# Attention stage rebuilt: two query blocks per weight slice, three groups projected ahead, and half of the out projection moved into the block products

**Profile.** How to read it: one execution, slowest core, us unless ns; L and a number is a source line. 1 busy time by engine, 2 the same in 40 slices (tenths; PEclk the granted TensorE clock), 3 DMA queues, 4 the chain that set the end, 5 groups by cost and what they waited for, 6 DMA issues and landing times.

```text
span 3365.4 us, 53019 instructions; the slowest of 8 cores (3346.2 to 3365.4 us)
## 1 busy us (share of the span) xinstructions
PE 3192.7 (95%) x17024; PEld 1536.6 (46%) x17024; DVE 2263.0 (67%) x3365; ACT 930.4 (28%) x1654; POOL 556.0 (17%) x489
## 2 busy tenths in 40 slices
PE   3889989999969999999999999999999999999997
PEld 1345545555524444444444444444444444444443
DVE  4578767666517765676677677878757766766677
ACT  2467767567601111110111011022111101110111
POOL 0222203122100000002101201322100030012026
PEclk9999999999989999999999999999999999999998
DMA  9999999997792223225222524877432252244258
GB/s 223 148 145 175 143 191 120 138 126 108 119 177 80 87 99 124 87 88 188 88 88 105 171 88 121 242 263 259 179 113 88 88 188 88 88 131 142 85 184 285
DMA packets 285273, 475.59 MB, mean 141 GB/s; under 512 B 83152, under 2 KB 230736, under 8 KB 242384
## 3 DMA queue, kind: packets, MB, share of 16 engines
q0 software_dynamic: 177552, 285.26, 37.6%
q1 hardware_dynamic: 107456, 186.94, 21.2%
HBM read 361.05 MB, written 75.50 MB: 130 GB/s over the span
## 4 chain that ended last, share of the span: by engine, by line
PE 84%; DMA 4%; SPq 3%; DVE 3%; issue 2%; ACT 2%; POOL 1%; DVEq 0%; POOLq 0%; ACTq 0%
PE bk L513 66%; PE pj L427 12%; PE pv L479 2%; PE ptp L463 2%; SPq L1276 2%; DMA x<-x 1%; SPq L1228 1%; PE scw L447 1%; DMA qa<-x 1%; DMA acc<-acc_scr 1%; DMA s_scr<-srow 1%; DVE sc L700 0%; ACT p L1066 0%; DMA wring<-wq 0%; DVE x L665 0%
## 5 line engine op out<-in xcount | busy, mean ns | idle before, releaser
L513 PE MATMUL bk<-xb,wqd 128*128 128x512 bf16 x3072 | 704.5, 379 | 0.0
L1127 ACT ACTIVATE dh<-bk 128x512 f32<-128x512 f32 x192 | 114.5, 596 | 1379.6 <-PE bk L513 1379.4
L513 PE MATMUL bk<-xb,wp 128*128 128x512 bf16 x2048 | 483.6, 379 | 0.0
L513 PEld LDWEIGHTS bk<-xb,wqd 128*128 128x128 bf16 x3072 | 300.6, 98 | 362.5
L513 PE MATMUL bk<-xb,wr 128*128 128x512 bf16 x2048 | 464.4, 379 | 0.9 <-DVE dh L857 0.9
L513 PE MATMUL bk<-fb,wqd 128*128 128x512 bf16 x1536 | 353.9, 380 | 6.9 <-DVE acc L852 6.8
L427 PE MATMUL pj<-xn2T,wring 128*128 128x512 bf16 x1344 | 318.0, 382 | 2.7 <-DVE t L677 2.2
L513 PEld LDWEIGHTS bk<-xb,wr 128*128 128x128 bf16 x2048 | 200.3, 98 | 242.8 <-issue 1.4
L513 PEld LDWEIGHTS bk<-xb,wp 128*128 128x128 bf16 x2048 | 200.4, 98 | 241.7
L1441 POOL DMA_DIRECT2D wr<-wgu x128 | 68.7, 537 | 1311.2 <-PE bk L513 1297.0
L700 DVE TENSOR_REDUCE sc<-scw 128x1 f32<-128x640 f32 x256 | 209.3, 818 | 112.0 <-PE scw L455 96.0
(11 more groups left out here) (96 smaller groups left out, 3631.7 us busy)
## 6 DMA issues: line engine op xcount, KB each, us to landing
wr<-wgu POOLq DMA_DIRECT2D x128, 1024.0 KB, 5.0
wr<-wd POOLq DMA_DIRECT2D x64, 1024.0 KB, 5.2
wring<-wq POOLq DMA_DIRECT2D x32, 1024.0 KB, 13.7
wring<-wo POOLq DMA_DIRECT2D x32, 1024.0 KB, 11.6
acc_scr<-acc SPq DMA_DIRECT2D x32, 1024.0 KB, 5.4
acc<-acc_scr SPq DMA_DIRECT2D x32, 1024.0 KB, 9.8
x<-x SPq DMA_DIRECT2D x16, 1024.0 KB, 10.4
s_scr<-srow SPq DMA_DIRECT2D x64, 256.0 KB, 7.5
```

The lines of the kernel that those rows point to most:

```text
L513: ins = pe.matmul(ps[:], left[:, k, :], right(u, blk, k), start=(start and k == 0), stop=(k == 7), skip_group_check=True)
L1127: s.activation(dh[u % 3][:, 0, :], x_bank(u)[:], AF.Copy, bias=0.0, scale=1.0).then_inc(x1_done, 1)
```

**Old kernel.**

| | us |
|---|---|
| median of three runs | 3545.53 |
| the three runs | 3376.74, 3545.53, 3855.25 |
| the profiled execution's own time | 3367.03 |
| its span on the slowest core | 3365.4 |
| TensorE busy | 3192.7 (95% of the span) |
| VectorE busy | 2263.0 (67%) |
| ScalarE busy | 930.4 (28%) |
| GpSimd busy | 556.0 (17%) |

**Computes.**

```python
xn = layernorm(x)                            # x: 1 x 16384 x 2048
# s = attention(xn): 16 heads of 128, 4 key/value heads, window of 512
xa = xn * rsqrt(mean(xn * xn) + EPS) * ln_w
q, k, v = xa @ wq, xa @ wk, xa @ wv          # 2048 -> 2048, 512, 512
q, k = rotate(q, cos, sin), rotate(k, cos, sin)
# a query sees the keys of its own and the 512 positions before it
scores = where(valid, q @ k.T / sqrt(128), min)
s = (softmax(scores) @ v) @ wo               # 2048 -> 2048
# f = ffn(xn): int8 weights, 2048 -> 8192 -> 2048
f = ((silu((xn @ w_gate) * s_gate) * ((xn @ w_up) * s_up)) @ w_down) * s_down
y = x + s * silu(f)
```

**Change tried.**

- Query blocks go in pairs: task n alternates between the two blocks of a pair for each head, so a slice of `wq` is loaded once for two blocks (16 slice loads instead of 32). The rotated queries live in a ring of 8 tiles.
- Twelve chunks, with the keys and values of three groups, come before the first attention step instead of eight chunks and two groups. TensorE transposes these twelve chunks by an identity, and ScalarE evicts them; the last eight still go through the DMA transpose. The value projection is done in tiles of 256 columns.
- The weighing by `ln_w` moves to GpSimd, and the scaling that ScalarE did moves to VectorE (`normed`).
- The 62 other query tiles, the keys and values of the last two groups, and 28 tiles of the out projection of blocks 0 and 1 are spread over the 256 steps by positions; 4 tiles are held for the last steps. Head outputs of blocks 0 and 1 are stored to DRAM and loaded back.
- The out projection of blocks 2 and 3 becomes 8 units of seven block products ("O" units) at the head of the FFN's sequence, in place of 32 tiles of 16 matmuls. Their input sums are made half by GpSimd in late attention steps and half by VectorE after the last head.
- The mask of the first block is split in a part of up to 512 columns and the two edges.

```diff
+def task_of(b, h):
+    return 32 * (b // 2) + 2 * h + b % 2
...
+def q_tiles(pair, j):
+    return [("Q", 2 * pair + i + 1, h) for h in (2 * j, 2 * j + 1) for i in range(2)]
+
+
+def o_tiles(j):
+    return [("O", i, c) for c in (2 * j, 2 * j + 1) for i in range(2)]
+
+
+def v_tiles(g, hf):
+    return [("V", g, 2 * c + hf) for c in range(4)]
+
+
+def k_tiles(c):
+    return [("K", g, j) for g in (3, 4) for j in (2 * c, 2 * c + 1)]
+
+
+def ahead_tiles():
+    out = []
+    for ch in range(NPRO):
+        if ch >= 4:
+            out.append(("K", ch // 4 - 1, ch % 4))
+        out += [("V", ch // 4, 2 * (ch % 4)), ("V", ch // 4, 2 * (ch % 4) + 1)]
+    return out + [("K", 2, c) for c in range(4)] + q_tiles(0, 0)[:2]
+
+
+def stream_segments():
+
+    seg = [(0, 4, q_tiles(0, 0)[2:]), (4, 14, q_tiles(0, 1))]
+    seg += [(14 + 14.3 * (j - 2), 14 + 14.3 * (j - 1), q_tiles(0, j)) for j in range(2, 8)]
+    seg += [(46, 58, v_tiles(3, 0)), (73, 79, v_tiles(4, 0)), (86, 92, v_tiles(3, 1)),
+            (92, 98, v_tiles(4, 1))]
+    seg += [(103, 119, k_tiles(0) + k_tiles(1)), (119, 127.5, q_tiles(1, 0))]
+    seg += [(127.5, 138, q_tiles(1, 1))]
+    seg += [(138 + 15 * (j - 2), 138 + 15 * (j - 1), q_tiles(1, j)) for j in range(2, 8)]
+    o = sum((o_tiles(j) for j in range(7)), [])
+    seg += [(144, 230, o[:16]), (230, 256, o[16:])]
+    return seg
+
...
     for p in range(2):
         for c in range(4):
...
+SUMS = ((3, 6, 4, ALU.subtract), (0, 4, 1, ALU.add), (2, 5, 1, ALU.subtract),
+        (5, 5, 4, ALU.add), (6, 6, 1, ALU.add))
 
 
...
+        def transposed_chunk(ch):
+            xn2_ready(pe, ch)
+            if ch == 0:
+                pe.wait_ge(idn_landed, 16)
+            if ch >= 2:
+                pe.wait_ge(xT_evicted, 2 * (ch - 1))
+            for hf in range(2):
+                for k in range(8):
+                    ins = pe.transpose(tt[2 * (ch % 2) + hf][:, k, :],
+                                       xn2_sb[ch % 2][:, 128 * (8 * hf + k):128 * (8 * hf + k + 1)],
+                                       idn_sb[:])
+                    if k == 7:
+                        ins.then_inc(tp_done, 1)
+
...
+            w = wslot[slot_of(SLICE[slice_key(TILES[t])])]
+            if kind == "V":
+                for k in range(16):
+                    ins = pe.matmul(ps[:, 0:256],
+                                    xn2T[g % 4][:, k, 128 * (j // 2):128 * (j // 2 + 1)],
+                                    w[:, 256 * k:256 * (k + 1)], start=(k == 0), stop=(k == 15))
+                    if k == 15:
+                        ins.then_inc(tile_done, 1)
+                return
             for k in range(8 * half, 8 * half + 8):
...
-                pe.matmul(sc[:, 0:512], idn_sb[:], m0_sb[:, qc, 0:512], start=False, stop=True)
-                pe.matmul(sc[:, 512:640], idn_sb[:], m0_sb[:, qc, 512:640],
-                          start=False, stop=True).then_inc(score_done, 1)
-            else:
-                pe.matmul(sc[:, 0:128], idn_sb[:], edge_sb[:, 0:128], start=False, stop=True)
-                pe.matmul(sc[:, 512:640], idn_sb[:], edge_sb[:, 128:256],
-                          start=False, stop=True).then_inc(score_done, 1)
+                pe.matmul(sc[:, 0:512 - 128 * qc], idn_sb[:], halo_sb[:, 0:512 - 128 * qc],
+                          start=False, stop=False)
+            pe.matmul(sc[:, 0:128], idn_sb[:], edge_sb[:, 0:128], start=False, stop=True)
+            pe.matmul(sc[:, 512:640], idn_sb[:], edge_sb[:, 128:256],
...
@@ -483,11 +663,16 @@
                 if c == 4:
                     ins.then_inc(pv_done, 1)
 
-        for t in range(len(AHEAD)):
-            tile_half(t, 0)
-            tile_half(t, 1)
-        for n in range(NS + 4):
-            halves = HALVES[n] if n < NS else []
+        for t, tile in enumerate(AHEAD):
+            kind, g, j = tile
+            if kind == "V" and g == 0 and j % 2 == 0:
+                transposed_chunk(j // 2)
...
+            if kind == "O":
+                return xo[:, BLOCK_AT[blk], k, :]
             return xb[:, blk, k, :]
...
-            if kind != "D" and p == 0:
-                pe.wait_ge(xcomb_done, n)
+            if kind == "O":
+                pe.wait_ge(xo_early_done, 5)
+                pe.wait_ge(xo_done, n)
...
+        def first_left_p():
+            v.wait_ge(tile_done, max(LAST_USER[LAST_IN_SLOT[i]] for i in (1, 2)) + 1)
+            left_p(0)
+
+        def late_sum(i):
+
+            dst, a, b, op = SUMS[i]
+            if i == 0:
+                v.wait_ge(out_evicted, NTASK)
+            v.tensor_tensor(xo[:, BLOCK_AT[dst], 4:8, :].rearrange("p k t -> p (k t)"),
+                            xo[:, BLOCK_AT[a], 4:8, :].rearrange("p k t -> p (k t)"),
+                            xo[:, BLOCK_AT[b], 4:8, :].rearrange("p k t -> p (k t)"),
+                            op).then_inc(xo_done, 1)
+
+        turned = [t for t in range(len(AHEAD)) if TILES[t][0] in "KQ"]
+        for ch in range(NPRO + 3):
...
+        def xT_evict(ch, hf):
+            g, c = divmod(ch, 4)
+            s.wait_ge(tp_done, 2 * ch + hf + 1)
+            s.activation(xn2T[g][:, 8 * hf:8 * hf + 8, 128 * c:128 * (c + 1)],
+                         tt[2 * (ch % 2) + hf][:, :, :], AF.Copy, bias=0.0,
+                         scale=1.0).then_inc(xT_evicted, 1)
...
+            task = n // 4
+            b, h = task_block(task), task_head(task)
             s.wait_ge(pv_done, n + 1)
-            s.activation(qa_sb[(b + 1) % 2][:, i // 4, :], pv[:], AF.Copy, bias=0.0,
-                         scale=1.0).then_inc(out_evicted, 1)
-
-        v0 = TILE["V", 0, 0]
-        for ch in range(9):
-            if ch < 8:
+            if b < 2:
+                if task >= 3:
+                    s.wait_ge(out_stored[task % 3], 16 * (task // 3))
+                dst = out_stage(task)
+            else:
+                if task == 32:
+                    for i in range(2):
+                        s.wait_ge(xn2T_landed[i], 16 * 4)
+                        s.wait_ge(xn_stored[i], 16 * 8)
+                dst = xo[:, BLOCK_AT[BASE_BLOCK[h // 8, b - 2]], h % 8, :]
...
+        def store_out(task):
+            b, h = task_block(task), task_head(task)
+            sp.wait_ge(out_evicted, task + 1)
+            sp.dma_start(out=out_dram[b][:, 512 * h:512 * (h + 1)], in_=out_stage(task)
+                         ).then_inc(out_stored[task % 3], 16)
+
+        def load_out(b, part):
+            if part == 0 and b == 0:
+                sp.wait_ge(tile_done, TILE["Q", 2, 15] + 1)
+            if b == 0:
+                for i in range(3):
+                    sp.wait_ge(out_stored[i], 16 * out_count(i, 16 * (part + 1)))
+            sp.dma_start(out=xn2T[1 + b][:, 8 * part:8 * part + 8, :],
+                         in_=out_dram[b][:, 4096 * part:4096 * (part + 1)].rearrange(
+                             "p (k t) -> p k t", t=512)).then_inc(oT_landed[b], 16)
 
...
+            place = hid_rows(s_dram, 1, h) if kind == "O" else acc_dram[h]
...
-            gp.dma_start(out=out, in_=src).then_inc(slice_landed[n % 4], 16)
+            kind, again, j = SLICES[n]
+            src = {"V": wv_in, "K": wk_in, "Q": wq_in, "O": wo_in}[kind][:, :, 256 * j:256 * (j + 1)]
+            if slot_before(n) is not None:
+                gp.wait_ge(tile_done, LAST_USER[slot_before(n)] + 1)
+            gp.dma_start(out=wslot[slot_of(n)].rearrange("p (k n) -> p k n", n=256), in_=src
+                         ).then_inc(slice_landed[slot_of(n)], 16)
+
+        def slices_behind(t):
+            for n in range(4, len(SLICES)):
+                if LAST_USER[slot_before(n)] == t:
+                    load_slice(n)
+
+        def weigh(ch, part, parts):
+            cols = slice(D // parts * part, D // parts * (part + 1))
+            if part == 0:
+                gp.wait_ge(z_done, ch + 1)
+                if ch == 2:
+                    gp.wait_ge(lnw_landed, 16)
+                if ch < NPRO + 2:
+                    gp.wait_ge(tp_done, 2 * (ch - 1))
+                else:
+                    gp.wait_ge(xn2T_landed[ch % 2], 16 * ((ch - NPRO) // 2))
+            ins = gp.tensor_tensor(xn2_sb[ch % 2][:, cols], x_buf(ch)[:, cols], lnwb[:, cols],
+                                   ALU.mult)
...
+            if kind == "O":
+                src = wob_in[j]
...
+        def early_sum(i):
+
+            dst, a, b, op = SUMS[i]
+            if i == 0:
+                gp.wait_ge(out_evicted, task_of(3, 11) + 1)
+                gp.wait_ge(tile_done, TILE["Q", 3, 15] + 1)
+            gp.tensor_tensor(xo[:, BLOCK_AT[dst], 0:4, :].rearrange("p k t -> p (k t)"),
+                             xo[:, BLOCK_AT[a], 0:4, :].rearrange("p k t -> p (k t)"),
+                             xo[:, BLOCK_AT[b], 0:4, :].rearrange("p k t -> p (k t)"),
+                             op).then_inc(xo_early_done, 1)
...
+            if n in (234, 237, 240, 243, 246):
+                early_sum((n - 234) // 3)
```

(197 more changed lines are left out.)

445 lines of the change are left out of this document (219 added, 226 removed).

**Outcome.** Slower: a run takes 1.6% more time than it did.

The changed kernel took 3419.65 to 3434.64 us in three runs; the kernel before took 3376.74 us, and 3367.03 us in its profiled execution. The ratio is 1.0162, with a 95% interval of 1.0121 to 1.0203, so the changed kernel is slower by 1.6%. Beside the experiments the kernel before was timed again: 18 runs took 3351.36 to 3386.24 us, all of them less than the changed kernel's shortest.

What follows compares the result with a forecast made beforehand. TensorE was taken to bound the kernel up to the FFN: 155 + 643 + 15 + 97 + 12 = 922 us against 1020, 98 us less than the profiled 3367, so 3270, stated as 3275 us; range 3230 to 3420.

Steps and rivals of the forecast that it cites:

- 643 us for the 256 steps: Attention steps: 615 us of summed work, raised to 643 us because ScalarE paces the first 100 steps.
- pace of 2.67 us for a step with a piece: Attention steps: a step with half a tile takes 2.67 us, 1.73 us for 8 projection matmuls and 0.94 us for attention.
- sum of TensorE's work, 615 us: Attention steps: 106 tiles at 3.46 us (366 us), 256 steps of 0.94 us and some 9 us for the mask.
- 28 us on top for the slower early steps: First 100 attention steps: little projection work and ScalarE's pace lift the steps from 615 to 643 us.
- ScalarE pace them at 2.3 us: First 100 attention steps: exponential and eviction take 1.49 us, with reads and swaps about 2.3 us a step.
- Forecast 155 us: Prologue: third group and 192 transposes added, no DMA transposes to wait for; about 155 us, 10 more than before.
- the third group: Prologue: a third group is done before the first step, counted within the 155 us.
- The forecast was 124 us: Behind the steps: 15 us for last steps, held tiles and sums, 97 us for 448 "O" unit matmuls, 12 us for stalls.
- The guess of 12 us for stalls: "O" units before the FFN: 12 us for stalls where their stores wait behind SyncE's transposes.
- The forecast's strongest way to a slower end: Before the FFN: prologue 200 us, steps 2.9 us each (742 us), "O" units 180 us; 1122 us, kernel 3470 us; slower: 0.08.

Runs made afterwards that it cites:

- the one with the sine product first: Changed kernel with GpSimd's sine product of a key tile ahead of the next chunk's weighing, and the five early input sums on VectorE; profiled execution 3384.52 us.

**Why the prediction was wrong.**

The prediction said 3275 us, some 98 us fewer, in a range up to 3420 us; the kernel became 1.6% slower, with 3420 to 3435 us.

**The main cause.** The change does not lessen TensorE's work, it moves it. Before and after, TensorE is busy for 3192.7 and 3202.2 us, with 17024 and 17536 matmuls: eight units of seven block products replace 512 matmuls by 448, 192 transposes are new, the value projection takes twice as many of half the width (320 more), and the mask 64 more. It takes about 100 us of work out of the 256 attention steps (135 tiles there before, 106 after, 3.46 us each) and adds work to the prologue and behind the steps. The stretches that gained work grew: on the median core the prologue from 138.0 to 176.3 us, and the passage from the last score to the FFN from 102.0 to 118.6 us. The stretch that lost work hardly shrank: from 771.4 to 747.9 us. With fewer pieces of projection work per step (a piece is half a tile, eight products of 512 columns, 1.73 us), and those unevenly placed, TensorE stood idle instead of finishing earlier: 96 us of the steps, against 46 us before.

**Why the steps gave so little back.** The prediction summed the work and took 643 us for the 256 steps; they took 746 us on the slowest core. Its pace of 2.67 us for a step with a piece is what a stretch of evenly filled steps reached. Its sum of TensorE's work, 615 us, was 34 us under the 649 us for which the engine was busy; some 15 us of that are the clock (an estimate: the granted share of 0.98 over 745 us). The step that failed was to add the work up, with 28 us on top for the slower early steps, as if full and empty steps evened out. In the changed kernel 82 steps have no piece, 28 have two and 5 have three; before, 270 pieces left only 8 steps empty. An empty step takes TensorE 0.94 us, but it took 1.56 to 2.05 us, as the exponential, the evictions and VectorE's work on the scores go on at their own pace, and during a step of two or three pieces those engines run dry. Putting at most one piece in a step, with nothing else changed, shortened the steps by 44 us (746 to 701, medians of the cores) and brought the ratio to the kernel before from 1.0162 to 0.9985 (0.9948 to 1.0021). This is the largest single part of the miss, and by itself about as large as the measured loss.

**A stall that no term had.** GpSimd makes five input sums beside the late steps. Three in a row lasted 12.07 us, and VectorE's normalisation, 0.39 us at the median, lasted 11.96 us beside them; TensorE stood for 8.8 us and did the next eight products at the lower clock, in 3.57 us. With the sums on VectorE, at 1.22 us each, the last 111 steps were 15 us shorter (335.4 to 320.0, in a run that also reordered GpSimd's work in the prologue), and 18 us shorter with the pieces spread (305.8 to 288.2): then a step with a piece took the forecast 2.67 us. The Trainium skill, "SBUF — State Buffer", section "Who interferes with whom", calls the port pair that the two engines share an exclusive lock that the second one waits for in full; the trace agrees, and shows the wait going on through three instructions.

**The first 96 steps.** The prediction had ScalarE pace them at 2.3 us; they took 2.98 us, 286 us in all. TensorE's work there is some 220 us (73 pieces of 1.73 us, 96 times 0.94 us, and the mask; the windows view has it busy for 235 us), VectorE was busy for 218 us and ScalarE for 198 us: three engines almost equally loaded, and in a chain. Spreading took 18 us off, some 5 of them by moving three pieces to later steps, and taking most of the chunk normalisation off VectorE 10 to 13 us. Leaving out three quarters of GpSimd's weighing, suspected to hold VectorE back, was worth 2 us. Some 35 to 40 us stay unexplained. The prediction weighed TensorE against ScalarE alone and left out VectorE, which had been busy for longer than ScalarE in the steps before (527 against 516 us of 740), and it added no loss for the coupling of the three. That this coupling makes the rest is argued, not shown.

**The prologue.** Forecast 155 us, called 10 more than before, although the same core had taken 140.3 us; measured 177.6 us on the slowest core. The mis-sized term is the third group. Between TensorE's first projection product and the first score the median core was busy for 109 us in place of 68 us and idle for 26 us in place of 23 us. The start won 7 us (the first product came at 41 us, not at 48 us), which does not pay for 41 us of work. The waits for DMA transposes went, as the prediction had said, but only 8 of their 56 us had lain behind the first product; GpSimd's weighing made TensorE wait for 11 us in their place. In the chain of waits the second slice of value weights lands at 52 us, and 23 value tiles at 1.73 us, 14 key and query tiles at 3.46 us and 11 us of transposes, 99 us, come behind it, so the forecast left 4 us for all idle time after 52 us:

```profile
3.40 48.25 DMA wring<-wv
51.90 3.58 PE pj L597 x16
...
93.35 0.68 DVE t L869
94.04 1.45 DVE xn L840 x2
96.32 0.82 DVE xn2T L852
97.43 2.23 issue
99.65 2.35 POOL xn L1634
102.00 1.24 POOL qsw L1644
...
154.05 15.66 DMA wring<-wq
```

The middle lines are the loop through VectorE and GpSimd that takes 10.7 us for a chunk. Reordering GpSimd's part of it brought it to some 9.5 us and the first score 4 us forward, so the loop makes a part of the idle time and not the growth; no run removed it. The load of the last weight slice in the chain took 15.7 us, but TensorE waited only 1.2 us for it.

**Behind the steps.** The forecast was 124 us. The median core took 118.6 us, the slowest 143.1 us. The guess of 12 us for stalls was enough for the median core; for the one core that counts it was too small. What stalled there was a weight load, where the guess had named output stores. TensorE's waits from 938 us to the FFN, on core 5 and then on core 1:

```profile
PE bk L697 <- DMA wr<-wob: 22.3, 1, 22.3
PE bk L697 <- DVE dh L1062: 9.0, 1, 9.0
```

```profile
PE bk L697 <- DVE dh L1062: 7.3, 1, 7.3
```

On core 5 one weight slice of 1 MB took 42.0 us to land, beside the transposes that load the FFN's inputs; the median of the eight is 14.5 us and the shortest 7.9 us. Between 955 and 1016 us core 5 moved 7.52 MB and core 1 12.88 MB, although the DMA engines were busy nearly throughout on both (the DMA view's first two lines, core 5):

```profile
DMA  9998399990089899579999999998999999999997
GB/s 218 220 232 196 54 147 280 253 49 16 11 93 242 164 236 153 56 101 153 102 68 80 40 28 29 32 35 23 185 41 30 27 32 16 21 193 295 236 285 253
```

It was no accident of one execution. With the pieces spread one core took 167.7 us for this stretch against a median of 118.6 us, and single cores took 133 to 154 us in four of the five other variants, while in the one with the sine product first all eight stayed at 116.7 to 120.2 us. The kernel before paid in this stretch too, in another way: SyncE's queue held the output stores back, and its cores took 92.7 to 106.6 us for it. Why one core is hit and another not is not settled; no run here separates it.

**What was right.** The passage to the FFN, forecast at 124 us, took 118.6 us on the median core, and the pace of a step with a piece came out once the pieces were spread and the sums moved. The halved loads took the DMA engines from a share of 1.01 to 0.45 in the steps, but that brought no time by itself, as TensorE had not waited for a load there. The forecast's strongest way to a slower end had a prologue of 200 us, steps of 2.9 us and units that take 180 us. Its steps came out (2.92 us a step, for another reason than it gave), the other two did not: the prologue took 177.6 us, and the whole passage with the units 143.1 us.

**What to carry to other kernels.**

Ask first whether a change lessens the work of the engine that bounds the kernel or only moves it: here its busy time stayed (3192.7 and 3202.2 us), so every microsecond had to come out of idle time. A stream of independent work laid beside a chain of dependent steps should be spread so that each step gets the same; with equal totals, spreading alone was worth 44 of 746 us. When the bounding engine's load in a step comes near that of the others, expect part of the saving to turn into idle time: here the early steps stayed 35 to 40 us over TensorE's work even with the pieces spread and most of the chunk normalisation left out. Check that a relieved resource was one that somebody waited for: the DMA engines' share was halved here, and no wait of TensorE in the steps had ended with a transfer.

**What the runs showed of the hardware.**

- GpSimd's elementwise sum of two bf16 operands of 128x2048 took 4.1 us (median of five), VectorE's 1.22 us. A tensor_scalar of VectorE that met three of them in a row was held for 11.96 us instead of 0.39 us.
- TensorE's granted clock was 0.50 (1.2 GHz) from 882 to 886 us, right after 8.8 us without a product; eight products of 512 columns took 3.57 us there.
- VectorE's normalisation of 128x640 took 0.51 us on average beside GpSimd's products, 0.44 us when the weighing among them was shortened, and 0.39 us at the median. The first 96 steps became 2 us shorter by it.
- A load of 1 MB issued in the same way took between 7.9 and 42.0 us on one core within some 150 us, the longest beside DMA transposes. Whether these made it long was not separated: another core with the same transposes had no such load.
